# Linear attention: three state sums as one running-sum instruction over interleaved chunks

**Trace summary.** One profiled execution on the slowest core, in us unless ns is written; L12 is line 12 of the kernel. 1 busy time (PEld: TensorE's weight loads), 2 busy tenths in 40 slices (PEclk: granted clock), 3 DMA queues, 4 the chain that ended last, 5 costly groups with the idle time before them and its releaser, 6 DMA issues.

```text
span 670.6 us, 23330 instructions
## 1 busy us (share of the span) xinstructions
PE 648.7 (97%) x9340; PEld 555.6 (83%) x9340; DVE 529.7 (79%) x1567; ACT 446.2 (67%) x888; POOL 250.2 (37%) x285
## 2 busy tenths in 40 slices
PE   7999999999999999999999999999989999999994
PEld 6778878888888888788888888887779999999983
DVE  6877888887798788888878887888888778666684
ACT  5766685679557766865785577577646665666656
POOL 6400014035114312340352143123305757766675
PEclk9999999999999999999999999999999999999999
DMA  7540010011101000100111010001041234354536
GB/s 223 153 79 2 3 34 18 18 35 34 33 11 57 18 19 19 48 19 18 34 35 34 11 38 6 18 19 34 2 115 33 73 93 138 99 159 129 167 134 192
DMA packets 46954, 40.28 MB, mean 60 GB/s; under 512 B 9152, under 2 KB 41536, under 8 KB 46848
## 3 DMA queue, kind: packets, MB, share of 16 engines
q1 hardware_dynamic: 37264, 25.78, 13.7%
q0 software_dynamic: 4784, 10.39, 4.5%
q10 hardware_dynamic: 4800, 2.62, 1.3%
HBM read 23.12 MB, written 15.66 MB: 58 GB/s over the span
## 4 chain that ended last, share of the span: by engine, by line
PE 70%; DVE 15%; ACT 9%; issue 2%; DMA 1%; POOL 1%; DVEq 0%; SPq 0%; ACTq 0%; POOLq 0%
PE banks_o L785 9%; PE banks_sc L602 5%; PE banks_o L579 5%; PE bank_u L615 4%; PE banks_o L594 3%; PE bank_q L460 3%; PE bank_q L464 3%; PE bank_q L461 3%; DVE work L1344 3%; PE bank_u L572 3%; PE bank_k L460 2%; PE banks_sc L474 2%; PE banks_sc L460 2%; ACT work L973 2%; PE bank_k L464 2%
## 5 line engine op out<-in xcount | busy, mean ns | idle before, releaser
L1802 POOL DMA_INDIRECT routed_rows<-routed,slot x64 | 63.0, 985 | 142.0 <-DVE slot L1340 107.1
L896 ACT ACTIVATE work<-bank_u 128x384 f32<-128x384 f32 x64 | 31.4, 491 | 72.1 <-PE bank_u L615 71.8
L1360 DVE TENSOR_TENSOR work<-banks_sc,causal 128x1024 f32<-128x1024 f32 x64 | 77.7, 1215 | 0.0
L785 PE MATMUL banks_o<-w,work 128*128 x624 | 76.2, 276 | 0.1
L785 PEld LDWEIGHTS banks_o<-w,work 128*128 128x128 f32 x624 | 73.0, 192 | 0.4 <-issue 0.2
L579 PE MATMUL banks_o<-v_aug,work 128*64 128x65 f32 x2048 | 70.7, 221 | 0.0
L579 PEld LDWEIGHTS banks_o<-v_aug,work 128*64 128x64 f32 x2048 | 65.3, 138 | 0.0
L1344 DVE SCALAR_TENSOR_TENSOR work<-bank_k,work 128x512 f32<-128x512 f32 x64 | 44.1, 689 | 20.9 <-ACT work L973 20.9
L1344 DVE SCALAR_TENSOR_TENSOR work<-bank_q,work 128x512 f32<-128x512 f32 x64 | 43.9, 686 | 19.2 <-ACT work L967 18.2
L602 PE MATMUL banks_sc<-work 64*64 64x128 f32 (+1 forms) x2048 | 55.3, 246 | 3.3 <-DVE oT_lo L1215 2.5
L1792 POOL TENSOR_TENSOR gT_lo<-work,gT_hi 128x512 fp32r<-128x512 f32 x28 | 37.2, 1349 | 50.4 <-DVE gT_hi L1274 50.4
(11 more groups left out here) (339 smaller groups left out, 1832.9 us busy)
## 6 DMA issues: line engine op xcount, KB each, us to landing
work<-in_L_attn_x SPq DMA_DIRECT2D x16, 256.0 KB, 3.0
xg_more<-routed_rows SPq DMA_DIRECT2D x20, 132.0 KB, 2.1
work<-routed_rows SPq DMA_DIRECT2D x19, 132.0 KB, 2.2
stage<-in_L_ffn_w SPq DMA_DIRECT2D x8, 256.0 KB, 2.6
moe_input<-routed SPq DMA_DIRECT2D x8, 256.0 KB, 2.2
work<-moe_input ACTq DMA_DIRECT2D x8, 256.0 KB
v_aug<-expert_results SPq DMA_DIRECT2D x4, 512.0 KB, 7.0
out<-work SPq DMA_DIRECT2D x6, 256.0 KB, 4.2
```

Source lines behind the costliest of these rows:

```text
L785: mm = pe.matmul(Y[t % 2][:, blk(k)], hTe[t % 2][:, f, blk(k)], w2[:, bass.ds(e[t] * F + f * D, D)], start=(f == 0), stop=(f == NF - 1))
L1360: dve.tensor_tensor(am_all.rearrange("p (x m) s -> p x (m s)", m=2), sc_banks.rearrange("p (x s) -> p x s", s=2 * P), causal[:, :, :].rear ...
L1802: pool.indirect_dma_start(rows_d, bass.IndirectOffsetOnAxis(slot[:, k, c:c + 1], 0), routed[:, c, k, :], None).then_inc(sct, 16)
```

**Timings so far.**

| | us |
|---|---|
| median of 3 runs | 673.5 (673.03 to 673.97) |
| the profiled execution's span | 670.6 |
| TensorE busy | 648.7 (97%) |
| VectorE busy | 529.7 (79%) |
| ScalarE busy | 446.2 (67%) |
| GpSimd busy | 250.2 (37%) |
| TensorE waiting for the low half before the scores, as listed by the view of waits | 2.5, 10 times |
| TensorE waiting for the states, as listed by the same view | 1.3, 3 times |
| VectorE idle before the first load of the input has landed | 2.66 |

**Reference program.**

```python
Q = phi(x @ Wq); K = phi(x @ Wk); V = x @ Wv      # per head, phi = elu + 1
KV = einsum('bhti,bhtj->bhtij', K, V)
S = cumsum(KV, axis=t);  z = cumsum(K, axis=t)
num = einsum('bhti,bhtij->bhtj', Q, S)
den = maximum(einsum('bhti,bhti->bht', Q, z), 1e-6)
out = (num / den) @ Wo
```

**Change tried.** The three chunks of the column products lie interleaved in the PSUM bank, chunk c of column j at 3j + c, and so do the states in SBUF. One `tensor_tensor_scan` computes `s = goes_on * s + u` along the 195 elements; `goes_on` is 0 at chunk 0 of each column and 1 elsewhere, and is written once at the start of the program. The column products write with a stride of 3 elements, the state products read with a stride of 3, and they wait for the one scan, where each chunk's wait was its own.

```diff
--- before.py
+++ after.py
@@ -109,7 +109,7 @@
         gT = [sb(f"gT_{k}", [P, NF, T], F32R) for k in ("hi", "lo")]
         oT = [sb(f"oT_{k}", [P, T], F32R) for k in ("hi", "lo")]
         o_raw = sb("o_raw", [P, T])
-        state = sb("state", [P, CH - 1, DV1])
+        state = sb("state", [P, DV1, CH - 1])
         routed = sb("routed", [P, CH, 2, ROW])
 
         work = sb("work", [P, WORK * T])
@@ -180,6 +180,8 @@
         z += [gT[n // 2][:, 2 * (n % 2):2 * (n % 2) + 2, :].rearrange("p f t -> p (f t)").bitcast(F32) for n in range(4)]
         z = [a.rearrange("p (c k d) -> p c k d", c=CH, k=2) for a in z]
         xT = [[sb(f"xT{n}_{k}", [P, WIDE], F32R) for k in ("hi", "lo")] for n in range(2)]
+
+        goes_on = xT[1][1][:, 0:(CH - 1) * DV1].bitcast(F32)
 
         stats = [sb(f"stats{n}", [P, CH, 6]) for n in range(3)]
         mv = [sb(f"mv{n}", [P, CH, 2]) for n in range(3)]
@@ -253,8 +255,8 @@
         q_relu, q_exp, k_relu, k_exp, v_sb, kt_sb, ot_raw, ot_hi, yT_sb = (
             sem(n) for n in ("q_relu", "q_exp", "k_relu", "k_exp", "v_sb", "kt_sb", "ot_raw", "ot_hi", "yT_sb"))
 
-        q_phi, k_phi, a_msk, s_part, s_sb, o_den, o_sb, ot_lo = (
-            sem(n) for n in ("q_phi", "k_phi", "a_msk", "s_part", "s_sb", "o_den", "o_sb", "ot_lo"))
+        q_phi, k_phi, a_msk, s_sb, o_den, o_sb, ot_lo = (
+            sem(n) for n in ("q_phi", "k_phi", "a_msk", "s_sb", "o_den", "o_sb", "ot_lo"))
 
         ln_st, ln_mv, ln_ve, ln_r, ln_x = ([sem(f"{a}{n}") for n in range(3)]
                                            for a in ("ln_st", "ln_mv", "ln_ve", "ln_r", "ln_x"))
@@ -569,7 +571,7 @@
                 pe.wait_ge(v_sb, 2 * CH * b + (CH if p < PAIRS // 2 else 2 * CH))
                 for c in range(CH - 1):
                     for h, hs in enumerate(HEADS):
-                        mm = pe.matmul(bkC[hs, blk(c, DV1)], ktok[:, c, hs],
+                        mm = pe.matmul(bkC[hs, c:(CH - 1) * DV1:CH - 1], ktok[:, c, hs],
                                        va[:, c, 2 * p + h, :], start=True, stop=True)
                 mm.then_inc(u_mm, 1)
                 pe.wait_ge(a_msk, g + 1)
@@ -582,17 +584,14 @@
             def across(g):
 
                 cur = g % 2
+                pe.wait_ge(s_sb, g + 1)
                 for c in range(1, CH):
-                    if c < CH - 1:
-                        pe.wait_ge(s_part, 2 * g + c)
-                    else:
-                        pe.wait_ge(s_sb, g + 1)
                     if c == 2 and g + 1 < B * PAIRS:
                         pe.wait_ge(v_sb, min(CH + g + 1, 2 * CH * B))
                     for n, rows in enumerate(HEADS):
                         for h, hs in enumerate(HEADS):
                             mm = pe.matmul((bkG, bkH)[h][rows, blk(c, DV1)], qT[cur][hs, blk(2 * c + n, DH)],
-                                           state[hs, c - 1, :], start=False, stop=(c == CH - 1))
+                                           state[hs, :, c - 1], start=False, stop=(c == CH - 1))
                 mm.then_inc(o_mm, 1)
 
             def scores(g):
@@ -1378,17 +1377,10 @@
 
             def states(g):
 
+
                 dve.wait_ge(u_mm, g + 1)
-                for c in range(CH - 1):
-                    u = bkC[:, c * DV1:(c + 1) * DV1]
-                    if c == 0:
-                        ins = dve.tensor_copy(state[:, 0, :], u)
-                    else:
-                        ins = dve.tensor_tensor(state[:, c, :], u, state[:, c - 1, :], ALU.add)
-                    if c < CH - 2:
-                        ins.then_inc(s_part, 1)
-                        dve.wait_ge(s_part, 2 * g + c + 1)
-                ins.then_inc(s_sb, 1)
+                dve.tensor_tensor_scan(state[:, :, :].rearrange("p j c -> p (j c)"), goes_on,
+                                       bkC[:, 0:(CH - 1) * DV1], 0.0, ALU.mult, ALU.add).then_inc(s_sb, 1)
 
             def w1_low(e):
                 dve.wait_ge(w1hi, e + 1)
@@ -1557,6 +1549,10 @@
 
             dve.memset(den[:, :], 1.0).then_inc(cnt_sb, 1)
             dve.memset(va[:, :, :, DH:DV1], 1.0).then_inc(cst_dve, 1)
+            dve.memset(goes_on, 1.0).then_inc(cst_dve, 1)
+            dve.wait_ge(cst_dve, 2)
+            dve.memset(goes_on.rearrange("p (j c) -> p j c", c=CH - 1)[:, :, 0], 0.0).then_inc(cst_dve, 1)
+            dve.wait_ge(cst_dve, 3)
 
             def part_low(n):
                 m, a, z_ = PARTS[n]
```

**After the run.** New time over old: 1.0031, so close to no change.

The changed kernel takes 675.3 us (675.29 to 675.49) against 673.0 us (672.55 to 673.97), medians of 5 runs each: 1.0031 times the time before, with a 95% interval of 1.0020 to 1.0042. It is slower by 2.3 us. The profiled executions have spans of 673.4 and 670.6 us.

The account below looks back on a forecast made before the run. TensorE was taken to bound the kernel, busy 97% of the span with 70% of the chain. A gain of 31 x 0.14 = 4.3 us, other terms at nothing, led to 669.5 us, range 666 to 679, 8 times in 10.

Parts of the forecast that it names:

- at 4 bytes an element in 65 columns I expect the stride to be hidden, but no row shows it: Column products' strided PSUM writes and state products' strided SBUF reads on TensorE: expected to cost nothing, without a supporting row.
- The strongest way to a slower kernel: Strided PSUM write slows column products by 0.3 us in each of 64 steps: +19 us, about 688 us; slower overall 0.28.
- The price of the scan: VectorE's scan of 195 elements: 0.57 us, estimated from 174 ns for 8 elements and 191 ns for 16.
- The gain that the scan sets free: Low half comes 0.17 us earlier; TensorE's next scores take up 0.14 us in about 31 of 64 steps: 4.3 us.
- the least value of 0.14: TensorE's loss before the scores in one step: at least 0.14 us, from last state-product weights loaded 309.16 to scores at 309.30.
- waiting for the whole scan costs nothing: State products wait for the whole scan, ready at about 308.5, before their start at 308.72: nothing lost in such a step.
- the three new memsets cost nothing: At the start, the three memsets fall into VectorE's wait for the first load: no cost.

**Why the prediction was wrong.**

**The main cause.** The kernel became slower by 2.3 us because TensorE's products of the queries with the states (the state products) now read the states in SBUF at a stride of three fp32 elements. One such matmul takes 257 ns in place of 218 ns in the trace, and a step of attention without other waits 0.18 us more (the 24 of a step overlap, so it is not 24 times 39 ns). With all of the change kept but a contiguous tensor (of zeros) read in its place, the kernel took 670.3 us, 0.59% less than before (interval 0.40 to 0.78%). With the strided read alone put into the kernel before, it took 680.3 us, 0.98% more; about 1.1 us of that comes from VectorE, whose copy and adds were slowed by the same layout. In the profiled steps of attention the read costs 6.4 us (481.8 against 475.4), and the rest of the change gives 4.2 us (475.4 against 479.6). The difference, 2.2 us, accounts for the measured loss of 2.3 us. Each of these sums is of one profiled execution.

**The step that failed: "at 4 bytes an element in 65 columns I expect the stride to be hidden, but no row shows it".** So the strided reads and writes stood in the sum at nothing. All rows at hand were of contiguous reads, and an expectation took the place of a term. The strided read measured 39 ns a matmul and 6.4 us in all, more than the whole expected gain of 4.3 us. It should have weighed as a rival with a price for each of 1536 recorded matmuls on the engine that is busy 97%. The measured time lies inside the stated range of 666 to 679 us, but no mechanism of the prediction leads to it: its sum gives a gain, and its one way to a loss gives 688 us. That part is luck.

**The strongest way to a slower kernel named the wrong half.** It put the loss on the strided write into PSUM. With that write alone the kernel before took 673.7 us, ratio 0.9996 (0.9983 to 1.0009), and the matmul stayed at 222 ns. The Trainium skill's page PSUM - Partial Sum Buffer, section Specifications (TRN2), has it that a non-contiguous access pattern slows matmuls significantly; for fp32 products of 65 moving columns this case's runs show no slowing. The strided read in SBUF was the loss: at 12 bytes an element it took 257 ns, at 16 bytes 295 ns, against 218 ns at 4. The Trainium skill's page Advanced Engine Details and Errata, section Memory Cachelines, says of SBUF that two hits on a 16-byte line are needed to hide its latency. By our estimate from it half of the elements are alone on their line at 12 bytes and all of them at 16; the matmul took 39 and 77 ns longer, one to two, which agrees. A stride of two elements, where by that rule nothing would be lost, was not run, so the reason behind the price stays open. The Trainium skill's page SBUF - State Buffer, in the note that stands in the section on the DMA port swizzle, puts the free stride at 4 fp32 elements; here four elements gave 295 ns against 218, and the measurement decides.

**The price of the scan held.** 0.57 us was estimated for 195 elements from scans of 8 and 16; the trace has 0.552 us (median), or 2.0 ns an element above the 174 ns of the one with 8. That agrees with the Trainium skill's page DVE: opcode table, instruction layouts, handler registers and perf-mode slots, section Datapath and trigger behaviour, by which the built-in scan runs at half throughput: the normalisation's multiplication, 512 elements in 692 ns, and the add of 65 in 226 ns are 1.04 ns an element apart. Three instructions of 0.67 us in sum became one of 0.55 us in each of 64 steps, 43.1 us in place of 35.5; VectorE's busy time as a whole fell by 6.5 us.

**The gain that the scan sets free held in sum, not in its parts.** It was forecast as about 31 steps of 0.14 us, 4.3 us: those in which the scores wait for the low half of the transposed output, which VectorE computes behind the states. With the strided read away, 4.2 us came; that the sum fits is luck. By the code the scores wait for the low half in 32 steps, but in only 17 of them did it end last: the 16 of places 6 and 7 among the eight pairs of heads of each sequence, counted from 0, and one of place 3. The 16 gave 0.2 us each, 3.1 us: the low half ended 0.20 us earlier, and TensorE's lost time there had been 0.23 us at place 7 and 0.48 us at place 6, not the least value of 0.14 read from the end of its weight loads. A step of place 6, first in the kernel before, then with the scan and the contiguous read:

```profile
300.68 0.44 PEld L594 LDWEIGHTS banks_o<-state,work 64*64 64x64 f32 x24
301.51 0.76 PEld L602 LDWEIGHTS banks_sc<-work 64*64 64x64 f32 x32 [0.39 <-DVE oT_lo L1215]
```

```profile
299.23 0.44 PEld L594 LDWEIGHTS banks_o<-held,work 64*64 64x64 f32 x24
299.81 0.76 PEld L602 LDWEIGHTS banks_sc<-work 64*64 64x64 f32 x32
```

From the first weight load of the state products to that of the scores it is 0.83 us, then 0.58; without a wait it is 0.35. Another 1.1 us came at place 3, behind the scores, and at place 0. The other steps that name the low half either had it done at the end of the step before (place 4) or were held until then by another wait (place 3).

**That waiting for the whole scan costs nothing was right for most steps.** TensorE's products with the masked scores cover the scan, and in a step without other waits the state products start 1.43 us after the column products (K^T V of the chunks) in both kernels. At place 6 they start 0.04 us later than before, where the scores wait for the low half anyway. TensorE's listed wait for the states rose only from 1.3 to 2.1 us, 3 times in both. **That the three new memsets cost nothing was right too:** VectorE's first statistics still start with the landing of the input, at 3.94 us, and the memsets had ended by 1.6 us.

**What to carry to other kernels.**

A layout that saves an instruction on one engine is paid for by whoever reads it next: count the reads, and on which engine they fall. Here one strided tensor is written once and read by 24 instructions in each step, on the engine that sets the time, so the stride belongs on the side that is read once or in the memory where it costs nothing (here PSUM, at a stride of three). And a term with no row behind it must be given a price and a chance, not be assumed away.

The time from the first weight load of one group to that of the next shows a loss that the busy time of a pipelined TensorE hides, when it is compared with a step that has no wait: 0.58 us against 0.35 us gave a loss of 0.23 us, where the gap between two weight loads showed 0.14. And a wait has to be looked at in each kind of step: the one step read here was neither the one with most to gain (0.48 us) nor typical of the 32 in which the program names that wait.

**What the runs showed of the hardware.**

- A matmul of a 64x64 fp32 block with 65 moving columns takes 218, 257 and 295 ns at SBUF strides of one, three and four elements, 0.6 and 1.2 ns a column more. The scores that follow such a group take 0.88 and 0.91 us and not 0.83.
- VectorE's copy and adds that write the same interleaved tensor (the adds after the first state read it too) take 248 and 250 ns at stride three and 275 and 278 ns at stride four, against 220 and 226 contiguous; PSUM read at stride three left both unchanged.
- In the changed kernel's profiled execution the granted clock of TensorE averaged 0.89 in the first 15 us and 0.57 from 8 to 12 us (1.00 before in both), and the weight loads of ten warm-up instructions took 2.31 us in place of 1.25. Ahead of the four transposes in front of them TensorE had loaded no weights for 1.64 us, against 1.31 us. Whether that comes from the change stays open; the profile of the kernel with the scan and the contiguous read, which has the same memsets, shows 1.00 there.
